# List walk of a graph kernel: one ready word per step for PE, loaded eight at a time

## The chip, the cores and the metric

The kernel runs on one core of a Trainium2 chip. The time is that of one execution on the device, in microseconds (us), as the median of several runs. PE is TensorE (matrix products; PEld its weight loads, PEq its instruction sequencer), DVE is VectorE, ACT is ScalarE, POOL is GpSimd, SP is SyncE, which issues DMA transfers.

## The reference, cut to what matters

A graph of 3125 nodes with 256 values each and 53125 edges (`src` to `dst`, a loop edge per node among them) goes through four layers, each followed by a residual sum and a layer norm:

```python
x = norm(x + edge_mlp(x, edge_attr, src, dst))   # per edge: tanh MLP on both ends, times a gate; mean by src
x = norm(x + gcn(x, src, dst))                   # two rounds of weighted neighbour sums
x = norm(x + sage(x, src, dst))                  # three rounds of neighbour means, two products each
x = norm(x + last(x, src, dst))                  # one linear layer, neighbour mean
```

From the second layer on, each neighbour sum is a product with the matrix that counts the edges between two nodes. This matrix and the sums of the first layer are built in the stage that the change touches.

## The kernel before, in words

Nodes are padded to 3200 = 128 x 25 and edges to 53248 = 416 x 128. The program has these stages, each a block with its own instruction list per engine and a barrier behind it.

1. *Tables* (up to about 108 us). PE multiplies the nodes by the first weights, 25 tiles; beside this DVE sorts the edges into 125 buckets (25 residues of the source by 5 blocks of targets) and writes the tables of the list walk: `table(k)`, six pieces, each from a product on PE into a row of 272 steps. Two pieces give `first_key` and `turn_words` (DVE's), two give `step_row` (SP's: where a step's rows begin), two give `step_bits` (PE's).
2. *Edge loop* (to about 1730 us): the tanh MLP for 4 x 128 edges per group; each edge's result is scattered to its place in `msgs`, sorted by bucket.
3. *List walk* (about 1730 to 2214 us, lines 1011 to 1295): 544 steps over `msgs`, 128 sorted edges each. A bucket has some four steps.
4. *Layers* two to four (to the end): `add_tile` (L986) multiplies parts of the count matrix, read back from memory into `ring`, by the node values.

A step of the list walk runs over four engines. SP loads the 128 rows of a step into one of 16 buffers (L1044). DVE compares them with running numbers and writes two masks, `at_dst` (L1097) and `at_src` (L1103), into one of 8 buffers, and counts `s_hot` up. PE waits for `s_hot`, multiplies the masks with one another in two halves of 320 columns (L1135: the counts of the bucket) and `at_src` with the rows (L1139: the sums of the sources, 257 columns), and counts `s_step` up. All of this accumulates in PSUM: the counts of three buckets in turn (`bC`), the sums of two residues in turn (`bS`). ACT waits for a bucket's last step, copies its counts out (L1266), clears them (L1268, counted in `s_turns`, for which DVE waits ahead of `at_src` three buckets later) and writes them to `counts`; behind the last bucket of a residue it copies the sums (L1273), clears them (L1275), and with POOL normalises 128 nodes.

Where a step accumulates differs from step to step, so PE's sequencer reads it from a table. PE loops 17 times over 32 steps. A pass begins with one load of four words into registers (L1126); a word holds the codes of eight steps, three bits each: a shift by 3u gives the code, the shift by 1 and `& 3` the place among three counts, `& 1` the side of the sums (L1131, L1132). From them come three register addresses, two for the counts and one for the sums. Register instructions, loads into registers and branches run on the sequencer, one after the other, between the instructions that it hands to PE.

After the walk the same block goes on with `ahead` on PE (L1144): the products of layer two for which all is there, into the banks `psum[0]` to `psum[4]`, after `s_turns` tells that all buckets are cleared.

Of the kernel before, what the change touches and what calls it, by code (L numbers as in the profile page):

```python
# [28 lines left out]
T = 25  # L29
# [15 lines left out]
B = 5  # L45
# [13 lines left out]
CODES, CODE = 8, 8  # L59
# [40 lines left out]
def build(nc, xT, x, src_col, dst_col, edge_T, W0, b0, W1, b1, W2b, Wg, gW, gb1, gb2, Wl, bl, Wr, W3, b3, out):  # L100
    ctx = ExitStack()
    with ctx:
# [33 lines left out]
        step_bits = T_buf[0:1, BW + 2 * NST:BW + 2 * NST + NST // CODES].bitcast(I32)  # L136
        turn_words = T_buf[0:1, BW + 3 * NST - NST // 4:BW + 3 * NST].bitcast(I32)
        ends = T_buf[0:1, BW + 3 * NST:BW + 3 * NST + BK].bitcast(I32).rearrange("p (a b) -> p a b", b=B)

        with ExitStack() as ec:  # L140
# [20 lines left out]
            with ExitStack() as sc:  # L161
                def ssb(name, shape, dt=F32):
                    return sb(name, shape, dt, sc)
# [30 lines left out]
                powers, marked = ssb("powers", [1, NST]), ssb("marked", [1, NST])  # L194
                bits_f = ssb("bits_f", [1, NST // CODES])
# [165 lines left out]
                def _(v):  # L361
# [5 lines left out]
                    for u in range(CODES):  # L367
                        ch.note(v.memset(powers[:].rearrange("p (k u) -> p k u", u=CODES)[:, :, u:u + 1],
                                         float(CODE ** u)))
# [12 lines left out]
                    for j, weight in ((2, 2.0), (3, 2.0), (4, -4.0)):  # L382
                        ch.link(v.scalar_tensor_tensor(sign[:], turned[:, j:j + 1], weight, sign[:], ALU.mult, ALU.add))
# [102 lines left out]
                    def table(k):  # L486

                        what, half = k // 2, k % 2
                        cols = slice(half * NH, (half + 1) * NH)
                        got = psum[7][0:1, 0:NH]  # L490
                        v.wait_ge(s_tab, k + 1)
                        if what == 0:
                            ch.note(v.tensor_tensor(marked[0:1, cols], got, fours[0:1, cols], ALU.mult))
                            v.tensor_scalar(first_key[:, cols], psum[7][:, 0:NH], float(P), None, ALU.mult
                                            ).then_inc(s_tev, 1)
                            ch.settle()
                            at = slice(half * NH // 4, (half + 1) * NH // 4)
                            ch.link(v.tensor_reduce(words_f[0:1, at],
                                                    marked[0:1, cols].rearrange("p (k u) -> p k u", u=4),
                                                    mybir.AxisListType.X, ALU.add))  # L500
                            ch.note(v.tensor_copy(turn_words[0:1, at], words_f[0:1, at]))
                        elif what == 1:
                            v.scalar_tensor_tensor(row_f[0:1, cols], iota_s[0:1, cols], float(C), got,
                                                   ALU.mult, ALU.add).then_inc(s_tev, 1)
                            v.wait_ge(s_tev, k + 1)
                            v.tensor_scalar(step_row[0:1, cols], row_f[0:1, cols], float(EP), None, ALU.min)
                        else:
                            v.tensor_tensor(marked[0:1, cols], got, powers[0:1, cols], ALU.mult).then_inc(s_tev, 1)
                            v.wait_ge(s_tev, k + 1)
                            at = slice(half * NH // CODES, (half + 1) * NH // CODES)  # L510
                            ch.link(v.tensor_reduce(bits_f[0:1, at],
                                                    marked[0:1, cols].rearrange("p (k u) -> p k u", u=CODES),
                                                    mybir.AxisListType.X, ALU.add))
                            v.tensor_copy(step_bits[0:1, at], bits_f[0:1, at])
# [489 lines left out]
        with ExitStack() as pc:  # L1004
# [33 lines left out]
            bC, bS = bank[:, 0:3 * CW], bank[:, 3 * CW:4 * CW]  # L1038
# [72 lines left out]
            def _(pe):  # L1111
# [11 lines left out]

                def body(it):
                    words = LOADS // CODES
                    _, bits = nc.values_load_multi_w_load_instructions(  # L1126
                        step_bits[0:1, bass.ds(it * words, words)], engines=[pe.engine], min_val=0,
                        max_val=CODE ** CODES - 1, skip_runtime_bounds_check_because="a word holds CODES codes")
                    for u in range(LOADS):
                        i = it * LOADS + u  # L1130
                        code = bits[u // CODES] >> (3 * (u % CODES))  # L1131
                        at, at_sum = ((code >> 1) & 3) * CW, (code & 1) * 512  # L1132
                        pe.wait_ge(s_hot, i + 1)
                        for half in range(2):
                            pe.matmul(bank[:, half * 512:half * 512 + 3 * CW + 512][:, bass.ds(at, NW)],  # L1135
# [3 lines left out]
                        pe.matmul(bS[:, bass.ds(at_sum, SW)], at_src[:, u % HOTS], rows[:, u % RS, 0:SW],  # L1139
# [4 lines left out]
                def ahead(dt):  # L1144

                    pe.wait_ge(s_turns, BK + 3)
                    for u in range(EARLY):
# [49 lines left out]
            def _(act):  # L1197
# [56 lines left out]
                def body(a, z):  # L1254
# [4 lines left out]
                    for b in range(B):  # L1259
# [11 lines left out]
                        if b == B - 1:  # L1271
                            wait(act, s_y, a - 1)
                            act.copy(spare[:, z], bS[:, z * 512:z * 512 + SW]).then_inc(s_sums, 1)  # L1273
                            act.wait_ge(s_sums, a + 1)
                            act.copy(bS[:, z * 512:z * 512 + SW], none[:, 0:SW])  # L1275
# [504 lines left out]
```

## Time and profile before

| | us |
|---|---|
| median of 3 runs | 3161.79 (3161.46 to 3161.83) |
| the profiled execution | 3161.76 |
| its span | 3159.9 |
| PE busy | 3066.6 (97%) |
| DVE busy | 2164.0 (68%) |
| ACT busy | 1540.1 (49%) |
| POOL busy | 1339.1 (42%) |

"Busy" counts an engine's own instructions; register, branch, semaphore and DMA-issuing instructions don't count, though they take time on a sequencer. In the rows below, "PEldq" and "SPq" are such instructions. A row of a group ends with the engine's idle time just before the group's instructions and what ended most of it; "issue" there means that the engine waited for nothing that the profile shows, only for its next instruction to be given out. `x544` is a count. Products on PE are pipelined, so two that overlap are both counted as busy.

### The profile page before, as it was taken

The page shows a single profiled execution, that of the slowest core. Times are in us where ns is not written, and L with a number is a line of the kernel's source. Part 1 is how long each engine was busy: PE and PEld are TensorE (multiplying, and loading weights), DVE is VectorE, ACT ScalarE, POOL GpSimd, SP SyncE. Part 2 cuts the span into 40 slices and gives each one's busy share as a digit, 9 for nine tenths or more (in the row PEclk, how much of TensorE's full clock was granted, in tenths as well). Part 3 has the DMA queues.
Part 4 walks back from the last instruction along what each step waited for, and adds up shares of the span by engine and source line. Part 5 has one row for each costly group of instructions (what it writes and reads, how often), then busy time and mean ns, then how long its engine had stood idle before and what let it go on. Part 6 is the DMA issues. An engine that isn't in the chain of part 4 may idle for free. (4 is left out here: it accounts for less than half of the span.)

```text
span 3159.9 us, 62941 instructions
## 1 busy us (share of the span) xinstructions
PE 3066.6 (97%) x16984; PEld 2402.4 (76%) x16985; DVE 2164.0 (68%) x5603; ACT 1540.1 (49%) x3079; POOL 1339.1 (42%) x1428
## 2 busy tenths in 40 slices
PE   7699999999999999999998999999999999999989
PEld 6588888888888888888887555555777788888777
DVE  7688888888888888888886777776355433335534
ACT  2366666666666666666664677773011110111255
POOL 2577777777777777777773111110100100000000
PEclk9899999999999999999999999999999999999999
DMA  4555555555555555555553888886767788888766
GB/s 155 162 166 160 166 164 164 164 163 162 164 164 164 164 163 165 163 164 164 165 161 96 272 262 258 261 255 208 235 198 202 212 271 258 252 248 272 215 133 131
DMA packets 378491, 605.66 MB, mean 192 GB/s; under 512 B 123777, under 2 KB 231258, under 8 KB 378394
## 3 DMA queue, kind: packets, MB, share of 16 engines
q1 hardware_dynamic: 262048, 300.42, 31.9%
q0 software_dynamic: 90352, 255.51, 28.8%
q10 hardware_dynamic: 25994, 48.53, 4.2%
q8 instruction: 49, 0.80, 0.1%
q14 instruction: 48, 0.39, 0.0%
HBM read 493.97 MB, written 130.80 MB: 198 GB/s over the span
## 5 line engine op out<-in xcount | busy, mean ns | idle before, releaser
L986 PE MATMUL bank<-parts,ring 128*128 128x512 f32 x2500 | 633.5, 402 | 3.4 <-PEq L1004 1.7
L986 PEld LDWEIGHTS bank<-parts,ring 128*128 128x128 f32 x2500 | 458.8, 188 | 111.5 <-issue 16.0
L628 POOL DMA_INDIRECT msgs<-rows_out,sidx x416 | 410.4, 987 | 152.1 <-issue 95.3
L621 POOL DMA_INDIRECT p_in<-p_tab,gidx x416 | 400.4, 962 | 139.7 <-issue 100.2
L621 POOL DMA_INDIRECT q_in<-q_tab,gidx x416 | 397.8, 956 | 126.7 <-issue 124.9
L683 PE MATMUL bank<-hidden1h,w1h 128*108 128x512 f32 x936 | 407.0, 435 | 2.2 <-DVE hidden2l L871 2.2
L683 PE MATMUL bank<-w2h,hidden2h 108*128 108x256 f32 x1248 | 401.4, 322 | 0.0
L1139 PE MATMUL bank<-R_buf,at_src 128*128 128x257 f32 x1088 | 377.3, 428 | 0.0
L684 PE MATMUL bank<-hidden1l,w1h 128*108 128x512 f32 x936 | 369.0, 394 | 0.0
L685 PE MATMUL bank<-hidden1h,w1l 128*108 128x512 f32 x936 | 367.6, 393 | 0.0
L790 ACT ACTIVATE hidden2h<-bank,b1c 108x512 fp32r<-108x512 f32 (+1 forms) x312 | 214.5, 688 | 297.2 <-PE bank L699 297.2
L685 PE MATMUL bank<-w2h,hidden2l 108*128 108x256 f32 x1248 | 351.0, 281 | 0.0
L684 PE MATMUL bank<-w2l,hidden2h 108*128 108x256 f32 x1248 | 350.8, 281 | 0.0
L871 DVE TENSOR_TENSOR hidden2l<-bank,hidden2h 108x512 fp32r<-108x512 f32 (+1 forms) x312 | 215.7, 691 | 117.8 <-ACT bank L793 107.4
L776 ACT ACTIVATE hidden1h<-bank 128x512 fp32r<-128x512 f32 x416 | 246.5, 593 | 55.8 <-PE bank L677 55.8
L802 ACT COPY R_buf<-bank 128x256 f32<-128x256 f32 x416 | 155.7, 374 | 209.7 <-PE bank L716 203.5
L677 PE MATMUL bank<-ident,R_buf 128*128 128x128 f32 x1664 | 235.7, 274 | 19.9 <-DVE R_buf L841 12.3
L683 PEld LDWEIGHTS bank<-w2h,hidden2h 108*128 108x128 f32 x1248 | 235.2, 188 | 21.3 <-DVE rows_out L910 11.8
L1395 POOL DMA_DIRECT2D counts_b<-counts x25 | 20.3, 812 | 544.0 <-PE bank L986 474.5
L1135 PE MATMUL bank<-at_dst,at_src 128*128 128x320 bf16 x1088 | 237.6, 300 | 12.9 <-DVE at_src L1103 10.5
L1097 DVE TENSOR_SCALAR at_dst<-iota_h,R_buf 128x640 bf16<-128x640 f16 x544 | 212.8, 391 | 52.4 <-PE bank L1139 31.4
L778 ACT ACTIVATE bank<-bank 128x512 f32<-128x512 f32 x416 | 242.1, 582 | 13.2
(260 smaller groups left out, 5900.0 us busy)
## 6 DMA issues: line engine op xcount, KB each, us to landing
ring<-counts SPq DMA_DIRECT2D x500, 320.0 KB, 4.8
R_buf<-msgs SPq DMA_DIRECT2D x544, 130.0 KB, 2.9
counts<-cells ACTq DMA_DIRECT2D x125, 320.0 KB, 3.2
eT<-in_edge_T SPq DMA_DIRECT2D x104, 256.0 KB, 2.9
counts_b<-counts POOLq DMA_DIRECT2D x25, 800.0 KB, 8.2
p_in<-p_tab,gidx POOLq DMA_INDIRECT x416, 3.2
q_in<-q_tab,gidx POOLq DMA_INDIRECT x416, 3.2
msgs<-rows_out,sidx POOLq DMA_INDIRECT x416, 2.7
```

What stands on the lines that cost most here:

```text
L621: pool.indirect_dma_start(out=rows_in[:, z, c], out_offset=None, in_=tab[:], in_offset=bass.IndirectOffsetOnAxis(ap=gidx[:, z, which, c:c ...
L628: pool.indirect_dma_start(out=msgs[:], in_=rows_out[:, z, c], in_offset=None, out_offset=bass.IndirectOffsetOnAxis(ap=sidx[:, z, c:c + 1], ...
L677: mm = pe.transpose(bT[c % 2][:, k * C:(k + 1) * C], pre1[:, z, c, k * P:(k + 1) * P], ident[:])
L683: pe.matmul(out, lh.bitcast(F32R), rh.bitcast(F32R), start=first, stop=False)
L684: pe.matmul(out, lh.bitcast(F32R), rl.bitcast(F32R), start=False, stop=False)
L685: return pe.matmul(out, ll.bitcast(F32R), rh.bitcast(F32R), start=False, stop=last)
L776: act.activation(hidden1h[:, z, :, e].bitcast(F32R), src, ACT.Tanh).then_inc(s_hi1, 1)
L778: act.activation(src, src, ACT.Tanh).then_inc(s_th1, 1)
L871: v.tensor_tensor(hidden2l[0:rows_m, z, m].bitcast(F32R), bH[m % 2][0:rows_m, :], hidden2h[0:rows_m, z, m], ALU.subtract).then_inc(s_lo2, 1)
L986: mm = pe.matmul(psum[i].rearrange("p (w c) -> p w c", w=2), ring[:, m % SLOTS, i * P:(i + 1) * P].bitcast(dt), parts[sides(k)[0]][:, :, a ...
L1135: pe.matmul(bank[:, half * 512:half * 512 + 3 * CW + 512][:, bass.ds(at, NW)], at_src[:, u % HOTS].bitcast(BF16)[:, 1:2 * P:2], at_dst[:, ...
L1139: pe.matmul(bS[:, bass.ds(at_sum, SW)], at_src[:, u % HOTS], rows[:, u % RS, 0:SW], start=False, stop=False, skip_group_check=True).then_i ...
```

## The change

The table of PE gets a word per step. DVE writes into it (place + 1) x 1024, plus 4096 for the second side of the sums: a product on PE gives 4 x side + place, and one instruction adds 1 and multiplies by 1024. The powers of eight, the product with them, the sum over eight steps and its copy go. PE takes the place with `& 3072`, already the distance in PSUM columns, and the side with `>> 12`. For that the sums move to the first two banks and the counts behind them. PE's loop keeps its 17 passes of 32 steps, and loads eight words at every eighth step. Since `ahead` uses the banks in which the sums now lie, it also waits for the last copy of the sums (`s_sums`), and ACT no longer clears the sums after their last two uses.

```diff
-CODES, CODE = 8, 8
+PLACE, SIDE = 1024, 4096
...
-        step_bits = T_buf[0:1, BW + 2 * NST:BW + 2 * NST + NST // CODES].bitcast(I32)
-        turn_words = T_buf[0:1, BW + 3 * NST - NST // 4:BW + 3 * NST].bitcast(I32)
+        places = T_buf[0:1, BW + 2 * NST:BW + 3 * NST].bitcast(I32)
+        turn_words = T_buf[0:1, BW + 3 * NST:BW + 3 * NST + NST // 4].bitcast(I32)
...
-                    for u in range(CODES):
-                        ch.note(v.memset(powers[:].rearrange("p (k u) -> p k u", u=CODES)[:, :, u:u + 1],
-                                         float(CODE ** u)))
...
-                            v.tensor_tensor(marked[0:1, cols], got, powers[0:1, cols], ALU.mult).then_inc(s_tev, 1)
-                            v.wait_ge(s_tev, k + 1)
-                            at = slice(half * NH // CODES, (half + 1) * NH // CODES)
-                            ch.link(v.tensor_reduce(bits_f[0:1, at],
-                                                    marked[0:1, cols].rearrange("p (k u) -> p k u", u=CODES),
-                                                    mybir.AxisListType.X, ALU.add))
-                            v.tensor_copy(step_bits[0:1, at], bits_f[0:1, at])
+                            v.tensor_scalar(places[0:1, cols], got, 1.0, float(PLACE), ALU.add, ALU.mult
+                                            ).then_inc(s_tev, 1)
...
-            bC, bS = bank[:, 0:3 * CW], bank[:, 3 * CW:4 * CW]
+            bC, bS = bank[:, CW:4 * CW], bank[:, 0:CW]
...
+                def load(k):
+                    _, words = nc.values_load_multi_w_load_instructions(
+                        places[0:1, bass.ds(8 * k, 8)], engines=[pe.engine], min_val=0, max_val=SIDE + 3 * PLACE,
+                        skip_runtime_bounds_check_because="one of three places and one of two sides")
+                    return words
+
                 def body(it):
-                    words = LOADS // CODES
-                    _, bits = nc.values_load_multi_w_load_instructions(
-                        step_bits[0:1, bass.ds(it * words, words)], engines=[pe.engine], min_val=0,
-                        max_val=CODE ** CODES - 1, skip_runtime_bounds_check_because="a word holds CODES codes")
                     for u in range(LOADS):
                         i = it * LOADS + u
-                        code = bits[u // CODES] >> (3 * (u % CODES))
-                        at, at_sum = ((code >> 1) & 3) * CW, (code & 1) * 512
+                        if u % 8 == 0:
+                            words = load(it * (LOADS // 8) + u // 8)
+                        word = words[u % 8]
+                        at, at_sum = word & (3 * PLACE), (word >> 12) * 512
                         pe.wait_ge(s_hot, i + 1)
                         for half in range(2):
-                            pe.matmul(bank[:, half * 512:half * 512 + 3 * CW + 512][:, bass.ds(at, NW)],
+                            pe.matmul(bank[:, half * 512:3 * CW + (half + 1) * 512][:, bass.ds(at, NW)],
...
-                        pe.matmul(bS[:, bass.ds(at_sum, SW)], at_src[:, u % HOTS], rows[:, u % RS, 0:SW],
+                        pe.matmul(bank[:, bass.ds(at_sum, SW)], at_src[:, u % HOTS], rows[:, u % RS, 0:SW],
...
                     pe.wait_ge(s_turns, BK + 3)
+                    pe.wait_ge(s_sums, T)
...
-                            act.wait_ge(s_sums, a + 1)
-                            act.copy(bS[:, z * 512:z * 512 + SW], none[:, 0:SW])
+                            if a + 2 < T:
+                                act.wait_ge(s_sums, a + 1)
+                                act.copy(bS[:, z * 512:z * 512 + SW], none[:, 0:SW])
```

## Rows read from the trace of the kernel before

**Rows 1.** Windows: the whole walk, and a dense part of it; columns in the first line.
```profile
core 0: us, PE busy (x) PEld busy (x) DVE busy (x) ACT busy (x) POOL busy (x), PEclk, DMA share, GB/s
1737.15:2204.68 467.53, 455.83 (x2176) 268.09 (x2176) 358.38 (x1085) 295.38 (x656) 61.36 (x96) 1.00 0.84 256
1745.00:1800.00 55.00, 53.59 (x257) 31.35 (x256) 40.65 (x127) 35.24 (x76) 6.21 (x10) 1.00 0.88 273
```

**Rows 2.** Groups by line in the walk: count, busy us, mean ns, idle before, its releasers.
```profile
L1135 PE MATMUL bank<-at_dst,at_src 128*128 128x320 bf16 x1088 | 237.6, 300 | 12.9 <-DVE at_src L1103 10.5 <-issue 2.5
L1097 DVE TENSOR_SCALAR at_dst<-iota_h,R_buf 128x640 bf16<-128x640 f16 x544 | 212.8, 391 | 52.4 <-PE bank L1139 31.4 <-DMA R_buf<-msgs 5.5 <-issue 0.8
L1103 DVE TENSOR_SCALAR at_src<-T_buf,R_buf 128x128 f32<-128x128 f32 x544 | 198.5, 365 | 51.6 <-ACT bank L1268 50.4 <-issue 0.2
...
L1135 PEld LDWEIGHTS bank<-at_dst,at_src 128*128 128x128 bf16 x1088 | 105.6, 97 | 127.1 <-issue 104.5
```

**Rows 3.** Waits of SP's queue in the walk: us in all, times, longest.
```profile
SPq L1044 <- PE bank L1139: 89.1, 341, 0.4
```

**Rows 4.** Single lines, PE's sequencer: count, ns min/median/max, first and last start.
```profile
L1135 PEldq FUSED_REGOPS  x1564: 46/46/113, 1737.1 to 2203.6; - x196
L1135 PEldq ALU_OP  x612: 36/36/41, 1736.9 to 2203.4; - x153
...
L1139 PEldq ALU_OP  x544: 32/32/32, 1737.3 to 2203.8; - x182
L1139 PEldq FUSED_REGOPS  x544: 60/60/60, 1737.4 to 2203.9; - x182
...
L1126 PEldq TENSOR_LOAD <-T_buf x17: 329/335/981, 1736.2 to 2177.1; - x17
...
L1141 PEldq COMPARE_BRANCH  x17: 76/208/239, 1763.8 to 2204.1; - x17
```

**Rows 5.** Order of time, PE's weight loads: start, us, line, idle before.
```profile
1894.01 0.22 PEld L1135 LDWEIGHTS bank<-at_dst,at_src 128*128 128x128 bf16 x2 [0.16 <-issue]
1894.36 0.30 PEld L1139 LDWEIGHTS bank<-R_buf,at_src 128*128 128x128 f32 x2
1894.78 0.22 PEld L1135 LDWEIGHTS bank<-at_dst,at_src 128*128 128x128 bf16 x2
...
1895.61 0.22 PEld L1135 LDWEIGHTS bank<-at_dst,at_src 128*128 128x128 bf16 x2 [0.18 <-issue]
...
1929.61 0.27 PEld L1135 LDWEIGHTS bank<-at_dst,at_src 128*128 128x128 bf16 x2 [1.00 <-issue]
```

**Rows 6.** Single lines, loads of 1, 8, 16 and 5 words into registers.
```profile
L1157 PEldq TENSOR_LOAD <-many x1: 318/318/318, 2204.2 to 2204.2; - x1
...
L1091 DVEq TENSOR_LOAD <-T_buf x17: 602/855/1184, 1735.1 to 2171.6; - x17
...
L1047 SPq TENSOR_LOAD <-T_buf x34: 969/1226/1764, 1730.7 to 2178.3; - x34
...
L1256 ACTq TENSOR_LOAD <-T_buf x25: 749/1662/2223, 1736.0 to 2145.9; - x25
```

**Rows 7.** Order of time, PE's products early in the walk: start, us, line.
```profile
1741.43 0.43 PE L1135 MATMUL bank<-at_dst,at_src 128*128 128x320 bf16 x2
...
1742.84 0.43 PE L1135 MATMUL bank<-at_dst,at_src 128*128 128x320 bf16 x2
```

**Rows 8.** Order of time, ACT behind the last step of the walk.
```profile
2205.44 0.70 ACT L1268 COPY bank<-none 128x640 f32<-128x640 f32 x1
...
2206.07 0.37 ACT L1273 COPY spare<-bank 128x257 f32<-128x257 f32 x1
```

**Rows 9.** Order of time at the tables' end; and landing of the stores (L229).
```profile
106.19 0.43 SPq L229 DMA_DIRECT2D q_tab<-q_out  x1
...
107.91 0.17 DVE L514 CAST T_buf<-bits_f 1x34 int32<-1x34 f32 x1
...
DMA to landing us min/median/max: 1.9/2.1/4.4
```

More of the change, by code:

```diff
@@ L135, in build @@
         step_row = T_buf[0:1, BW + NST:BW + 2 * NST].bitcast(I32)
-        step_bits = T_buf[0:1, BW + 2 * NST:BW + 2 * NST + NST // CODES].bitcast(I32)
-        turn_words = T_buf[0:1, BW + 3 * NST - NST // 4:BW + 3 * NST].bitcast(I32)
-        ends = T_buf[0:1, BW + 3 * NST:BW + 3 * NST + BK].bitcast(I32).rearrange("p (a b) -> p a b", b=B)
+        places = T_buf[0:1, BW + 2 * NST:BW + 3 * NST].bitcast(I32)
+        turn_words = T_buf[0:1, BW + 3 * NST:BW + 3 * NST + NST // 4].bitcast(I32)
+        ends = T_buf[0:1, BW + 13 * NST // 4:BW + 13 * NST // 4 + BK].bitcast(I32).rearrange("p (a b) -> p a b", b=B)
         with ExitStack() as ec:
@@ L193, in build @@
                 row_f = ssb("row_f", [1, NST])
-                powers, marked = ssb("powers", [1, NST]), ssb("marked", [1, NST])
-                bits_f = ssb("bits_f", [1, NST // CODES])
+                marked = ssb("marked", [1, NST])
                 fours, words_f = ssb("fours", [1, NST]), ssb("words_f", [1, NST // 4])
@@ L381, in _ @@
                     ch.link(v.tensor_tensor(sign[:], turned[:, 0:1], turned[:, 1:2], ALU.subtract))
-                    for j, weight in ((2, 2.0), (3, 2.0), (4, -4.0)):
+                    ch.link(v.scalar_tensor_tensor(sign[:], sign[:], float(SIDE // PLACE), turned[:, 2:3],
+                                                   ALU.mult, ALU.add))
+                    for j, weight in ((3, 1.0), (4, -2.0)):
                         ch.link(v.scalar_tensor_tensor(sign[:], turned[:, j:j + 1], weight, sign[:], ALU.mult, ALU.add))
```

## The prediction

> **What bounds the kernel now.** I read the busy lines of the page first, then the chain of waits, then the stretch of the list walk by windows, groups, waits and single instructions. The chain that ended last goes back only to 2230.6 us, behind the stage that changes, so it can't say what the walk costs; but from the walk's end on PE hardly pauses, so what the walk gives or takes shifts the end one for one. The walk lasts 467.5 us for 544 steps, 0.859 us each, at a full granted clock [rows 1]. PE looks busy in 456 of these, yet the groups show weight loads that stand idle 127 us before the count products, 104.5 us of it ended by "issue": PE's own sequencer had not yet given out the instruction. The wait for DVE's masks is 10.5 us in all [rows 2]. DVE in turn waits 31.4 us for PE and 50.4 us for ACT, and SP waits 89.1 us for PE [rows 2, 3]: all have slack against PE.
>
> So the sequencer is the bound, and its work per step can be read. The counts in [rows 4] tell what is issued: on the line of the count products 1564 fused register instructions (two addresses in each of 544 steps, and a fused shift in seven steps of eight, 476) and 612 plain ones (a mask in each step, a plain shift in one of eight, 68); on the line of the sum product one mask and one fused address per step; besides, one addition per step for the wait. In [rows 5] a step whose word needs the plain shift lasts 0.77 us (1894.01 to 1894.78), the next, with the fused shift, 0.83 us. From the sum's first weight load to the next count load, 0.42 us (1894.36 to 1894.78), lie addition, shift, mask and address, 36+36+36+46 = 154 ns by [rows 4], so each instruction takes its duration plus about 0.065 us, the issue of the products included. Check: seven instructions with a fused shift of about 0.10 last 0.355 + 7 x 0.068 = 0.83 us.
>
> At the turn of a pass the idle time before the load is 1.00 us where 0.16 is usual [rows 5]: 0.84 us for branch, address and load. A pass is then 28 x 0.83 + 4 x 0.77 + 0.84 = 27.2 us, 17 of them 462 us: only 5 us of the 467.5 are anything else.
>
> **The change, part by part.** *Decoding.* A word per step needs no shift before the mask: one instruction less. Place needs no multiplication, only an address; I price its fused instruction at today's 46 ns. The mask of the sum goes too, replaced by a shift that I expect to be merged into the sum's address instruction, since neighbouring shifts are merged today. That one then costs more than its 60 ns and less than the 113 ns of the costliest two-shift one [rows 4]; I take 90. The step becomes addition 36, mask 36, addresses 46 and 46, sum 90 = 254 ns, plus 5 x 0.07 = 0.604 us. If the shift stays by itself it is 36+36+46+46+36+60 = 260 ns, plus 6 x 0.07 = 0.68 us. Both stay in the range.
>
> *Loads.* The one load of four words per pass (median 0.335 us) becomes four loads of eight, at PE's sequencer with nothing beside them but the products already issued. Each brings an address instruction of 0.068 + 0.065 us and its own time d plus 0.06. The trace has no load of eight words on PE. Below it stand 0.318 for one word and 0.335 for four; above it, on other engines, 0.855 median and 1.18 at most for eight words on DVE, 1.23 median for sixteen on SP, 1.66 median and 2.22 at most for five on ACT [rows 4, 6]. A straight line from PE's four words to SP's sixteen gives 0.63 for eight. I take 0.70, between this estimate and DVE's median for the same eight words; 0.335 and 1.18 mark the range, ACT's figure is a rival. Branch and counter remain: 36 + 208 ns + 0.12 = 0.36 us per pass.
>
> *Sum.* A pass is 32 x 0.604 + 4 x (0.19 + 0.70) + 0.36 = 19.33 + 3.56 + 0.36 = 23.25 us; 17 passes make 395 us, 0.727 per step. Under this lies a second floor. When the queue was full, early in the walk, two steps took 1742.84 - 1741.43 = 1.41 us [rows 7]: 0.705 us per step for the products alone, 384 us in all. With the two floors 3% apart, and masks that come less far ahead than today, I add 13 us of waits (10.5 today): 408 us. The loads don't stop PE at once: the sequencer's 0.604 against 0.705 builds a lead of about 0.8 us in eight steps, which hides most of a load group of 0.89.
>
> *Hidden parts.* The eight small memsets and the shorter table work on DVE are before the first loop. DVE's last table write ends at 108.08, while the last table store, issued at 106.19 with a median landing of 2.1 us, lands about 108.3 and holds the stage's end [rows 9]; so up to 0.6 us of saved DVE work gives 0, and at most 0.6. The DMAs that the walk issues are the same ones in the same order.
>
> *The added wait.* PE's first products of the next stage wait for the sums' copy, which ends at 2206.44, 0.30 us behind the clear that they wait for now (2206.14) [rows 8]. Behind that wait stands all of PE. Cost 0.3 us. The dropped clear of 0.38 us follows that copy and frees ACT for the last normalisation, which PE doesn't need yet: 0.
>
> Gain: 467.5 - 408 - 0.3 = 59 us. The profiled execution took 3161.76 us (span 3159.9 and 1.9 around it), the median is 3161.79; the forecast is **3103 us**.
>
> **Rivals.**
> *B, the products bind.* If a load of eight words costs about what four do, a pass is 19.33 + 2.1 + 0.36 = 21.8 us, 0.68 per step, below the 0.705 of the products. Then 384 + 10.5 = 394 us and 3088 us in all. For it: one and four words differ by 17 ns on PE. Against it: eight on DVE cost 0.855.
>
> *C, the shift isn't merged.* 32 x 0.68 + 3.56 + 0.36 = 25.7 us per pass, 437 + 13 = 450 us, 3144 us. For it: a merged chain of a shift and multiplications occurs nowhere in the rows. Against it: the two neighbouring shifts of today are one instruction, and the whole of each address is.
>
> *D, the transfers bind.* The DMA engines are busy 0.84 of the walk [rows 1], 0.72 us per step, the same floor again. If 0.95 is the most that can be had, a step is 0.76 us: 413 + 13 = 426 us and 3120 us; by the denser stretch (0.88 at 0.855 us per step) 0.79 and 3138. For it: rows and counts would have to flow at 256 x 467.5 / 408 = 293 GB/s, where 273 stands in the dense stretch. Against it: DVE waits only 5.5 us for rows [rows 2], and sixteen buffers stand between.
>
> *E, slower: the loads eat the gain.* A load on PE's sequencer might stall as ACT's five words do, 1.66 us at the median [rows 6]. Then 19.33 + 4 x 1.85 + 0.36 = 27.1 us per pass, 461 + 13 = 474 us: 3168 us. It decides from d = 1.57, where a pass lasts (467.5 - 13)/17 = 26.7. Against it: PE's own load never took over 0.98 [rows 4].
> A rule of the Trainium skill speaks for this rival: Runtime: NRT & Kernel Launch, section Instruction fetch mechanics, holds that a load into registers costs some 200 ns per register, even in bulk. By it eight words are 1.6 us, an estimate, and the time would be 3164 us, no change; but PE's four words would be 0.8 us where the row has 0.335, so here the measurement decides.
>
> **How the numbers follow.** A measurement of this kernel can tell 0.2%, 6.3 us, from no change. Chances: forecast 0.58, B 0.14, C 0.13, D 0.09, E 0.06. The first four are faster, 0.94; of E, half is within 0.2% and half beyond: 0.03 and 0.03. The range goes from 3086 (B with little waiting) to 3142 (C's near half, D whole); left out are the best of B, 0.04, the worse half of C, 0.07, E, 0.06, and a little of the forecast's tails.
>
> **What would show it.** On the count line the fused instructions should drop to 1088 and the plain ones to 544; on the sum line none plain and 544 fused of about 90 ns (C: 544 plain, 60 ns). 68 loads on PE with a mean near 0.70 (B: 0.35; E: over 1.5). Steps of 0.60 to 0.71 us between loads; the idle time by "issue" collects ahead of every eighth step. The walk lasts about 408 us, and PE's first product after it waits for the sums' copy. The forecast is wrong if steps without a load stay above 0.75 us, or if PE's waits for DVE, or DVE's for rows, exceed 30 us.

## The result, and the profile after

The changed kernel takes 3104.62 us (median of four runs, 3102.57 to 3108.83) where the kernel before, run beside it, takes 3161.81: a ratio of 0.9819, with a 95% interval from 0.9802 to 0.9836. The forecast was 3103. Its profiled execution took 3104.97 us (span 3103.2), 56.8 less than that of before.

The lines of the code have moved a little: the count products are now L1132, the sum product L1136, the load L1118, the branch L1138; DVE's masks L1090 and L1096, ACT's clear L1266, SP's rows L1037. First the windows, whole walk and dense part, with the columns of [rows 1]:

```profile
1735.25:2149.25 414.00, 397.86 (x2176) 282.38 (x2176) 339.88 (x1084) 292.00 (x655) 62.73 (x96) 1.00 0.91 288
1745.00:1800.00 55.00, 53.68 (x300) 38.59 (x299) 46.74 (x151) 41.48 (x91) 8.06 (x13) 1.00 0.98 312
```

The walk went from 467.5 to 414.0 us, 0.761 per step. The other 3.3 us lie outside: the walk begins 1.9 earlier, and behind it another 1.35 are gone. Neither can be told from scatter: a repeat of the kernel before (below) began its walk at 1734.9 and not at 1737.15, and the stretch behind the walk took 955.2 us before, 954.0 after and 953.9 to 962.4 in the other runs of the changed kernel and its variants.

The groups by line in the walk, as [rows 2]:

```profile
L1136 PE MATMUL bank<-R_buf,at_src 128*128 128x257 f32 x1088 | 331.1, 386 | 0.0
L1132 PE MATMUL bank<-at_dst,at_src 128*128 128x320 bf16 x1088 | 237.9, 300 | 17.6 <-DVE at_src L1096 14.4 <-issue 2.6
L1090 DVE TENSOR_SCALAR at_dst<-iota_h,R_buf 128x640 bf16<-128x640 f16 x542 | 209.0, 386 | 26.0 <-PE bank L1136 20.1 <-DMA R_buf<-msgs 4.6 <-issue 0.3
L1096 DVE TENSOR_SCALAR at_src<-T_buf,R_buf 128x128 f32<-128x128 f32 x542 | 202.1, 373 | 43.1 <-ACT bank L1266 42.0 <-issue 0.3
L1132 PEld LDWEIGHTS bank<-at_dst,at_src 128*128 128x128 bf16 x1088 | 106.5, 98 | 110.6 <-issue 38.1
```

The idle time of the weight loads that "issue" ended fell from 104.5 to 38.1 us. PE waits 14.4 us for masks (10.5 before), DVE 4.6 us for rows (5.5): no other engine has become the bound. But the others have less time to spare, as the waits of SP's queue for PE tell (89.1 us in [rows 3]):

```profile
SPq L1037 <- PE bank L1136: 12.5, 37, 1.2
```

PE's sequencer, single lines, as [rows 4]:

```profile
L1132 PEldq FUSED_REGOPS  x1088: 37/44/56, 1735.2 to 2147.6; - x182
L1132 PEldq ALU_OP  x544: 36/36/36, 1735.1 to 2147.4; - x182
...
L1136 PEldq FUSED_REGOPS  x544: 78/78/103, 1735.4 to 2147.8; - x182
...
L1118 PEldq TENSOR_LOAD <-T_buf x68: 587/668/1627, 1734.1 to 2142.4; - x68
L1118 PEldq FUSED_REGOPS  x51: 69/69/79, 1740.1 to 2142.3; - x51
```

The instructions are the forecast's: two addresses (44 ns at the median, 46.5 on the mean) and one mask per step, and for the sum one fused instruction in which the shift is merged, 78 ns. The loads take 587 ns at least, 668 at the median, 1627 at most; the mean over the 68 is 0.862 us.

Where the rest of the waiting is, the order of time of PE's weight loads shows, as in [rows 5] (start, us, line, idle before):

```profile
1895.45 0.31 PEld L1132 LDWEIGHTS bank<-at_dst,at_src 128*128 128x128 bf16 x2
...
1896.16 0.31 PEld L1132 LDWEIGHTS bank<-at_dst,at_src 128*128 128x128 bf16 x2
...
1896.86 0.31 PEld L1132 LDWEIGHTS bank<-at_dst,at_src 128*128 128x128 bf16 x2
...
1897.57 0.31 PEld L1132 LDWEIGHTS bank<-at_dst,at_src 128*128 128x128 bf16 x2
...
1899.21 0.23 PEld L1132 LDWEIGHTS bank<-at_dst,at_src 128*128 128x128 bf16 x2 [0.97 <-issue]
```

Between two loads a step lasts 0.705 us, the products' own pace; at the eighth step PE runs dry, here for 0.97 us. The waits (us in all, times, longest) count 64 such stalls:

```profile
PEld bank L1132 <- issue: 38.1, 64, 1.9
```

How long the sequencer itself takes for a step, the starts of its additions for the wait (L1130, one per step) show; these are the eight between two of the loads:

```profile
L1130 PEldq ALU_OP  x8: 36/36/36, 1892.4 to 1896.7; - x8
```

Seven steps take 4.3 us, 0.61 each, while PE takes 0.705: the sequencer runs ahead between loads. Over the whole walk the steps with neither a load nor a branch take 0.616 us each where nothing disturbs them, and 0.618 on the mean of all 476. So the sequencer itself waits for some 1 us in the whole walk, and that PE waits for masks costs it nothing.

At the walk's end PE waits for the sums' copy, 1.86 us where it was 1.51 for the clear, so 0.35 us more. The order of time on PE:

```profile
2148.65 0.60 PE L1136 MATMUL bank<-R_buf,at_src 128*128 128x257 f32 x2
2151.10 1.63 PE L979 MATMUL bank<-parts,ring 128*128 128x512 f32 x6 [1.86 <-ACT spare L1271]
```

### The profile page after: what moved, and what is told of

It reads as the page before. It is cut to its first block and busy times, and to the rows that moved or that the text cites. A ratio compares the mean times of both kernels' runs of the same rounds, so it can differ in the third digit from the quotient of the medians.

```text
span 3103.2 us, 61940 instructions
## 1 busy us (share of the span) xinstructions
PE 3003.6 (97%) x16983; PEld 2413.1 (78%) x16985; DVE 2144.7 (69%) x5591; ACT 1536.6 (50%) x3077; POOL 1339.6 (43%) x1428
## 3 DMA queue, kind: packets, MB, share of 16 engines
q1 hardware_dynamic: 262048, 300.42, 32.2%
## 5 line engine op out<-in xcount | busy, mean ns | idle before, releaser
L621 POOL DMA_INDIRECT msgs<-rows_out,sidx x416 | 410.1, 986 | 152.1 <-issue 95.7
L676 PE MATMUL bank<-w2h,hidden2h 108*128 108x256 f32 x1248 | 401.5, 322 | 0.0
L1136 PE MATMUL bank<-R_buf,at_src 128*128 128x257 f32 x1088 | 331.1, 386 | 0.0
L1132 PE MATMUL bank<-at_dst,at_src 128*128 128x320 bf16 x1088 | 237.9, 300 | 17.6 <-DVE at_src L1096 14.4
L709 PE MATMUL bank<-wg,eT 128*128 128x256 f32 x832 | 248.2, 379 | 0.0
```

The source lines that it names most:

```text
L621: pool.indirect_dma_start(out=msgs[:], in_=rows_out[:, z, c], in_offset=None, out_offset=bass.IndirectOffsetOnAxis(ap=sidx[:, z, c:c + 1], ...
L676: pe.matmul(out, lh.bitcast(F32R), rh.bitcast(F32R), start=first, stop=False)
L709: pe.matmul(bO[c % 2][:, D:2 * D], eT[:, z, e], wg[:], start=True, stop=True).then_inc(s_L2, 1)
L1132: pe.matmul(bank[:, half * 512:3 * CW + (half + 1) * 512][:, bass.ds(at, NW)], at_src[:, u % HOTS].bitcast(BF16)[:, 1:2 * P:2], at_dst[:, ...
L1136: pe.matmul(bank[:, bass.ds(at_sum, SW)], at_src[:, u % HOTS], rows[:, u % RS, 0:SW], start=False, stop=False, skip_group_check=True).then ...
```

## The experiments

The theory, T: what decides is the time of PE's sequencer summed over everything that it does, loads included, with the products' 0.705 us per step as a floor, and each eight-word load costs more than forecast because work beside it makes it longer. Rivals: products or transfers bind already; a load hides behind products already given out; a load's length varies by itself.

The kernel before, run beside each kernel, took 3158.80 us beside the first two, the one with one more instruction and the one with thin rows; 3162.89 beside the loads with a reader, the old decoding with eights, the sixteen words and PE written out; and 3160.51 beside the other four. Where no ratio stands, a kernel ran once.

### What a load costs by itself

A first kernel put loads whose values nobody uses ahead of the walk, and one put such loads into the kernel before:

```diff
+                for turn in range(5):
+                    for n in (1, 2, 4, 8, 16):
+                        nc.values_load_multi_w_load_instructions(places[0:1, 32 * turn:32 * turn + n], engines=[pe.engine], ...
```

> The changed kernel with 25 more loads into PE's registers ahead of the walk, 1, 2, 4, 8 and 16 words in turn, five turns, while the other engines have little to do. It measures the price of a load by its words. Theory T: eight words cost about 0.59 us wherever nothing disturbs them (the shortest of the 68 loads in the changed kernel is 587 ns), and the long ones of the walk (up to 1627 ns) come from what the rest of the kernel does. Expected: 1 word 0.32, 2 and 4 words 0.33, 8 words 0.59, 16 words about 1.0 (SP's shortest was 0.97), each within 5%. Rival: the length varies by itself, then the loads of eight spread here too, 0.59 to over 1.0. The walk behind it is to stay at 414 us.

```diff
+                        if u in (8, 16, 24):
+                            nc.values_load_multi_w_load_instructions(step_row[0:1, bass.ds(it * LOADS + u, 8)], engines=[pe.engine], ...
```

> The kernel before, with three more loads of eight words into PE's registers per pass (51 in all, unused). It prices the load by itself under the old decoding, where the sequencer sets every step. Theory T: each costs its address instruction, 0.13, and 0.06 + 0.86, in all 1.05 us, all of it seen in the end: walk 467.5 + 53 = 521 us, 3215 us. Rival, a load is mostly hidden behind products already given out: walk 467 to 480 us.

Neither tells anything of its question: the traces hold 68 loads and 17 loads in the walk, none of the added ones, since loads without a reader were dropped from the program. What ran were the changed kernel (3100.94 us) and the kernel before (3158.80, the same as the kernel before itself beside it) once more, with walks of 411.0 and 467.5 us. As repeats they give the scatter: the mean load of the changed kernel was 0.80 us here and 0.86 in the first profile. What the first had expected of each length is tested by the third kernel below, what the second had expected by the old decoding with eights.

So the loads got a reader, a product of zeros whose address comes from the last word:

```diff
+                for turn in range(8):
+                    for n in (1, 2, 4, 8, 16):
+                        _, got = nc.values_load_multi_w_load_instructions(places[0:1, 32 * turn:32 * turn + n], ...
+                        pe.matmul(bank[:, 0:3 * CW + 512][:, bass.ds(got[-1] & (3 * PLACE), NW)], none_b[:, 0:P],
+                                  none_b[:, 0:NW], start=False, stop=False, skip_group_check=True)
```

> The changed kernel with 40 more loads into PE's registers ahead of the walk, 1, 2, 4, 8 and 16 words in turn, eight turns, each followed by a product of zeros whose address comes from the last word. While they run, rows and masks fill their buffers and then the other engines wait for PE, so at least the later turns have no work beside them. It measures the price of a load by its words. Theory T: eight words cost 0.59 us where nothing disturbs them (the shortest of the 68 loads in the changed kernel is 587 ns), and what is above comes from the other engines' work and the transfers of the walk. Expected in the later turns: 1 word 0.32, 2 and 4 words 0.33, 8 words 0.59, 16 words about 1.0 (SP's shortest was 0.97), each within 5%. Rival: the length varies by itself; then the loads of eight spread in the quiet turns too, 0.59 to over 1.0. The walk behind stays near 412 us.

One turn of five loads, 1, 2, 4, 8 and 16 words, each a single line of the trace (count, ns min/median/max, starts):

```profile
L1119 PEldq TENSOR_LOAD <-T_buf x1: 303/303/303, 1757.8 to 1757.8; - x1
L1119 PEldq TENSOR_LOAD <-T_buf x1: 547/547/547, 1758.4 to 1758.4; - x1
L1119 PEldq TENSOR_LOAD <-T_buf x1: 334/334/334, 1759.2 to 1759.2; - x1
L1119 PEldq TENSOR_LOAD <-T_buf x1: 590/590/590, 1759.8 to 1759.8; - x1
L1119 PEldq TENSOR_LOAD <-T_buf x1: 1106/1106/1106, 1760.7 to 1760.7; - x1
```

and the windows over this turn and the two behind it, columns as in [rows 1]:

```profile
1757.80:1771.50 13.70, 7.11 (x16) 1.64 (x16) 0.00 (x0) 0.00 (x0) 0.00 (x0) 0.50 0.00 0
```

DVE, ACT, POOL and the DMA engines do nothing in this stretch, and the seven turns after the first agree within 10 ns. So the length does not vary by itself: alone, eight words cost 0.59 us, and what the walk adds to that comes from the work beside it. Nor does the clock decide it: PE's granted clock was 0.50 here (the lower of its two levels, 1.2 GHz), to which it had fallen when PE stood idle between 1724 and 1728 us, and 1.00 (2.4 GHz) in the walk of the changed kernel, where the shortest load of eight took 0.587. The walk behind took 410.1 us, as expected. Two lines missed. Sixteen words took 1.10, not 1.0. And two words took longer than four. One word more costs 0.24 us, four words together cost 0.03 more than one, and each further four 0.26. It looks as if four words can be fetched in one go, and fewer go one by one.

### The same loads under the old decoding

The old decoding with four loads of eight words per pass in place of one of four; its table has four words per pass, so that only the first load of a pass begins at a multiple of four words:

```diff
-                    _, bits = nc.values_load_multi_w_load_instructions(
-                        step_bits[0:1, bass.ds(it * words, words)], engines=[pe.engine], min_val=0,
...
                     for u in range(LOADS):
+                        if u % CODES == 0:
+                            _, bits = nc.values_load_multi_w_load_instructions(
+                                eights[0:1, bass.ds(it * words + u // CODES, 8)], engines=[pe.engine], min_val=0,
...
-                        code = bits[u // CODES] >> (3 * (u % CODES))
+                        code = bits[0] >> (3 * (u % CODES))
```

> The kernel before with its old decoding, but four loads of eight words per pass in place of one of four words (only the first word of each is used). It prices the change's loads by themselves under a decoding that sets every step. Theory T: the sequencer's time counts whole: three loads more per pass, each 0.13 for the address, 0.06 and about 0.83 us, and the first longer by 0.4, so 17 x (3 x 1.02 + 0.4) = 59 us more: walk 526 us, time 3159 + 59 = 3218 us. Rival, a load hides behind products already given out: walk 467 to 485 us, under 3180.

It took 3299.45 us, with a walk of 604.2: 137 us more, not 59. The loads, one line of the trace:

```profile
L1129 PEldq TENSOR_LOAD <-T_buf x68: 595/2174/3640, 1734.8 to 2330.9; - x68
```

By their place in the pass, the 17 that begin at a multiple of four words took 0.60 us at least and 0.73 on the mean; the 51 others 1.93 at least and 2.40 on the mean. 1.93 is one word (0.30) and seven times 0.23: word by word. With these lengths the sum comes out: the loads take 68 x 1.98 - 17 x 0.44 = 127 us more, what stands around the 51 added ones (0.12 each, by the starts of the sequencer's instructions) 6 more, and the other steps 4 more (0.836 us each and not 0.829), 137 in all. Under a decoding that sets every step, the whole length of a load is paid, and the rival by which it hides is out.

That a load's start decides was then tried on the changed kernel, its table moved up by one word:

```diff
-        places = T_buf[0:1, BW + 2 * NST:BW + 3 * NST].bitcast(I32)
+        places = T_buf[0:1, BW + 2 * NST + 1:BW + 3 * NST + 1].bitcast(I32)
```

> The changed kernel with the table of places moved up by one word (the two tables behind it by four), so that no load of eight begins at a multiple of four words. In the run with old decoding, loads of eight that began elsewhere took 1.93 us at least and 2.3 to 2.4 on the mean, those that began at a multiple of four 0.60. Theory T (four words at a time where the start allows it, else word by word, and the sequencer's time counts): 8 x 0.592 + 0.09 + 0.19 + 2.4 = 7.4 us per eight steps, 0.93 per step, a walk of 500 to 515 us and about 3195, slower than the kernel before. Rival, the start does not matter and the long loads there had another cause: walk 414, 3103.

```profile
L1118 PEldq TENSOR_LOAD <-T_buf x68: 1932/2544/3825, 1734.4 to 2248.9; - x68
```

3214.59 us, against 3160.51 of the kernel before beside it, with a walk of 520.3, a little more than T's 500 to 515. The same change with its table one word further on is 54 us slower than no change. This is slower still than rival E's 3168, and it also explains the row on which that rival stood: ACT's five words of [rows 6] begin at multiples of five, and the seven of the 25 loads where that is a multiple of four are the seven shortest, 0.75 to 1.27 us; the other eighteen took 1.38 to 2.22.

The Trainium skill, Runtime: NRT & Kernel Launch, section Instruction fetch mechanics, puts a load into registers, there of the runtime's own, at some 200 ns per register even in bulk. The runs agree with it where words go one by one (0.24 us each, and 1.93 for eight); where a load begins at a multiple of four words they do not (0.59 for eight, 0.07 per word).

### Does the sequencer still decide?

One more register instruction per step, a mask that changes nothing:

```diff
-                        at, at_sum = word & (3 * PLACE), (word >> 12) * 512
+                        at, at_sum = (word & 8191) & (3 * PLACE), (word >> 12) * 512
```

> The changed kernel with one more register instruction in each step (a mask that changes nothing). Theory T: the sequencer's time still decides together with the products. A step's decoding rises from 0.59 to about 0.69 us, just below the products' 0.705, so no lead is built between two loads and each load is paid whole: 8 x 0.69 + 0.19 + 0.86 + 0.09 = 6.66 us per eight steps, 0.83 per step, a walk of about 453 us and 3144 us in all. Rival, the products (or the transfers) bind and the sequencer has room: walk 414, 3105 us.

```profile
L1132 PEldq ALU_OP  x1088: 32/34/36, 1735.7 to 2192.4; - x182
```

The row holds the 544 instructions more. The time was 3153.90, the walk 457.6, some 5 us over T's 453: 43.6 us more than the first profile of the changed kernel, with loads that were 68 x 0.08 = 5.4 us shorter. So an instruction of 34 ns costs 49 / 544 = 0.09 us. The starts of the additions between two loads, as above, say the same, seven steps in 4.9 us:

```profile
L1130 PEldq ALU_OP  x8: 36/36/36, 1891.3 to 1896.2; - x8
```

The products did not bind. The Trainium skill, Perfetto Trace Analysis, section Sequencer-only Instruction, holds that the profile shows of such an instruction only its execution, and not its decoding and what follows; the 0.056 us beyond the row's 34 ns agree with that.

The loads alone, shorter or fewer:

```diff
-                        places[0:1, bass.ds(8 * k, 8)], engines=[pe.engine], min_val=0, max_val=SIDE + 3 * PLACE,
+                        places[0:1, bass.ds(4 * k, 4)], engines=[pe.engine], min_val=0, max_val=SIDE + 3 * PLACE,
...
-                        if u % 8 == 0:
-                            words = load(it * (LOADS // 8) + u // 8)
-                        word = words[u % 8]
+                        if u % 4 == 0:
+                            words = load(it * (LOADS // 4) + u // 4)
+                        word = words[u % 4]
```

> The changed kernel with four words per load, eight loads per pass. Theory T: 0.592 + 0.01 + (0.19 + 0.41)/4 = 0.753 us of sequencer per step, above the products' 0.705, so there is no lead to hide in and all of it counts: walk 410 + about 5 = 415 to 420 us, no gain over eight words although each load is half as long (0.41: between 0.334 in the quiet run and 0.437, the mean of the loads of four in the kernel before). Rival, a load of 0.334 always hides behind the step already given out: walk 390 to 395.

```profile
L1118 PEldq TENSOR_LOAD <-T_buf x136: 327/334/1189, 1732.9 to 2159.8; - x136
```

3123.35 us, walk 429.8: not only no gain but 16 us lost, more than expected, although the median load takes 0.334. And with 16 in place of 8 in the same lines:

> The changed kernel with 16 words per load: two loads per pass in place of four. Sequencer: 0.592 + (0.19 + 1.3)/16 + 0.01 = 0.695 us per step (1.3 for a load is SP's median of the same size), just below the products' 0.705. Theory T with a lead that grows over sixteen steps to 1.8 us: nearly all of a load hides, walk 394 to 398 us, 3083 to 3087. Theory T with a lead of at most one step: of each load 1.3 + 0.19 - 0.7 = 0.8 us shows, 34 x 0.8 = 27 us: walk 411, as with eight words, 3101. Rival, a load costs in proportion to its words, or more for long ones (SP's longest took 1.9): walk above 415.

```profile
L1118 PEldq TENSOR_LOAD <-T_buf x34: 1102/1546/2861, 1732.9 to 2125.6; - x34
```

3099.32 us, ratio 0.9798 (0.9784 to 0.9811), walk 404.2: between the two forms of T (394 to 398 where the lead hides nearly all of a load, 411 where it hides one step's worth); why, the sum over all runs shows. The interval overlaps that of the change.

### Where the loads' extra time comes from

SP fetches only the two key columns of a row, 16 bytes in place of 1040; the sums of the sources are then made of old values:

```diff
-                    sp.dma_start(rows[:, u], msgs[bass.ds(at, P), :]).then_inc(s_row[u], 16)
+                    sp.dma_start(rows[:, u, D:RW], msgs[bass.ds(at, P), D:RW]).then_inc(s_row[u], 16)
```

> The changed kernel with SP's row transfers in the walk cut to the two key columns (16 bytes of a row in place of 1040); the 256 message values are not loaded, so the sums of the sources are made of old values. The number of transfers, of waits and of instructions stays. Theory T: the long loads into PE's registers (mean 0.86 us, shortest 0.59) come from the row transfers; without their bytes nearly all take 0.59, which hides behind the one step of products already given out, and the walk comes to the products' floor, 385 to 395 us (3078 to 3086). Rival 1, the loads' spread has another cause: their mean stays near 0.86 and the walk near 410. Rival 2, the transfers themselves were the bound of the walk: DVE's wait for rows (4.6 us in the changed kernel) has little to give, so by this rival the walk falls although the loads keep their mean.

```profile
1745.00:2125.00 380.00, 375.03 (x2073) 268.18 (x2072) 324.35 (x1040) 289.03 (x651) 62.99 (x96) 1.00 0.40 117
```

```profile
L1118 PEldq TENSOR_LOAD <-T_buf x68: 587/592/1078, 1732.4 to 2128.2; - x68
```

With the DMA share at 0.40 the median load falls to 592 ns, the longest to 1078 and the mean to 0.68: the bytes of the rows have a part in the length, as T says, but not all. 18 of the 68 still take over 0.65 us, 17 of them in the walk. The time was 3096.32, the walk 401.5, neither T's 385 to 395 nor the rival's 410.

What stands beside the long loads, the traces tell: a store of counts, which ACT issues once per bucket. In the run with thin rows every one of these 17 began 0.5 to 1.3 us behind the issue of a store, and not one of the short ones did. In the changed kernel 35 loads began 0.4 to 2.2 us behind one: 31 of them took over 0.65 us, and their mean was 1.10. Of the 33 others 3 did, with a mean of 0.61, although the DMA engines were as busy beside them (0.93 of the loads' first 0.59 us, against 0.94). The load behind which PE ran dry for 0.97 us above is one of the first kind (an order of time, and a single line):

```profile
1896.60 0.33 ACTq L1267 DMA_DIRECT2D counts<-cells  x1
L1118 PEldq TENSOR_LOAD <-T_buf x1: 1372/1372/1372, 1897.5 to 1897.5; - x1
```

With full rows a store also takes longer to land than with thin ones (KB each, median us to landing, the changed kernel first):

```profile
counts<-cells ACTq DMA_DIRECT2D x124, 320.0 KB, 3.7
counts<-cells ACTq DMA_DIRECT2D x124, 320.0 KB, 2.2
```

This fits rows that lengthen the loads by way of the stores. That the stores are the cause is not shown: no run left them out.

### What lies under the sequencer

PE's 17 passes written out, so that counter, branch and the addresses of the loads go:

```diff
-                with pe.Fori(0, NST // LOADS) as it:
+                for it in range(NST // LOADS):
                     body(it)
```

> The changed kernel with PE's loop of 17 passes written out: no counter, no branch, and the addresses of the loads and the values of the waits are constants. Per step the sequencer needs 0.59 - 0.10 = 0.49 us (no addition), per load 0.06 + 0.83 in place of 0.19 + 0.83: 8 x 0.49 + 0.89 = 4.8 us per eight steps where the products want 5.64. Theory T: with so much room the products bind and the loads hide: 544 x 0.705 = 384 + some 7 us of waits = 391 us of walk, 21 us less than the changed kernel (about 3080 on a chip where before takes 3159). Rival 1: the sequencer can't get more than about one step ahead of PE, whatever room it has; then of each load what is over 0.65 us still shows, on the mean of the 68 loads 0.27 us, 18 us: walk about 405, 3094. Rival 2: the longer instruction list has to be fetched, and PE waits for it: not below 412.

```profile
DVE at_dst L1090 <- DMA R_buf<-msgs: 28.1, 39, 3.9
PEld bank L1132 <- issue: 18.2, 27, 1.6
```

3098.65 us, ratio 0.9795 (0.9782 to 0.9809), walk 398.7: below 412, so a longer instruction list doesn't hold PE back, but not T's 391, and 6 us below the 405 of the rival with a lead of one step. The waits (us in all, times, longest; of the loads' line up to 2127 us) show what came in between: DVE now waits 28.1 us for rows, 4.6 in the changed kernel, and SP waits only 0.3 us for PE. It took two more runs to tell whether SP or its transfers were late. The first has four words per load beside the written-out loop (the edit of four words above):

> PE's loop written out, and four words per load. Sequencer: 0.49 + (0.06 + 0.41)/4 = 0.61 us per step, well under 0.705, and no load is longer than the one step that is always given out ahead. Theory T: PE's stalls by issue (18.6 us with eight words) go. But in that run SP waited only 0.3 us for PE and DVE 28.1 us for rows: the rows have become the next bound, so the walk stays at 393 to 398 us, 3092 to 3098 where before takes 3163. Rival, PE's loads were still all that held it: 386 to 389 us.

3101.67 us, ratio 0.9813 (0.9799 to 0.9826), walk 406.6, DVE's wait for rows 34.2 us: longer than expected, and not to be told from the change itself. The second also writes out SP's loop:

```diff
-                with sp.Fori(1, NST // RS) as it:
+                for it in range(1, NST // RS):
                     body(it, False)
```

> As the run before, and SP's loop over rows written out too: no counter, no branch, constant waits. It asks what makes the rows late once PE is fast. Theory T: SP's own sequencer (0.33 us per DMA issue, its waits and registers, a load of 16 words of 1.2 to 1.3 us and a branch per 16 steps, in all some 0.72 per step): with less of it the rows run ahead again, DVE's wait for rows falls under 10 us and the walk to 386 to 390 us, 3085 to 3090. Rival, the transfers themselves (the DMA engines are busy 0.94 of the time): SP gives them out earlier, they land later, and the walk stays at 393 to 398 us.

```profile
DVE at_src L1096 <- ACT bank L1266: 37.4, 40, 2.2
PEld bank L1132 <- issue: 15.3, 32, 1.4
DVE at_dst L1090 <- DMA R_buf<-msgs: 5.2, 5, 3.3
```

3090.41 us, ratio 0.9778 (0.9764 to 0.9791), walk 396.8. DVE's wait for rows is back at 5.2 us and SP waits 32.2 us for PE, with the DMA engines busy 0.95 of the time: it was SP's own sequencer that was late, not the transfers. This version is faster than both kernels; its interval lies below that of the change. The walk did not reach 386 to 390: stalls by "issue" remain, 15.3 us up to 2127 us and 17.1 in the whole walk. DVE's 37.4 us for ACT's clears are no more than in [rows 2] (50.4).

### The sum over all runs

"Sequencer" is added up from what the starts of its register instructions show in each form. With the new decoding a step takes 0.616 us, with one more instruction 0.707; a load adds its own length and 0.19, the end of a pass 0.40. With the old decoding a step takes 0.829 us (0.836 with eights), and 0.12 and 0.41 are added. Written out, a step takes some 0.52 us where it need not wait, and a load its length and 0.06.

| run | mean load, us | sequencer, us | walk, us | walk less the larger of sequencer and 384 |
|---|---|---|---|---|
| before | 0.44 | 468 | 467.5 | 0 |
| old decoding, eights | 1.98 | 605 | 604.2 | 0 |
| the change | 0.86 | 413 | 414.0 | 1 |
| table moved by a word | 2.45 | 521 | 520.3 | -1 |
| one more instruction | 0.78 | 458 | 457.6 | 0 |
| four words per load | 0.45 | 429 | 429.8 | 1 |
| sixteen words | 1.60 | 403 | 404.2 | 1 |
| thin rows | 0.68 | 401 | 401.5 | 0 |
| PE written out | 0.82 | 343 | 398.7 | 15 |
| the same, four words | 0.49 | 358 | 406.6 | 23 |
| PE and SP written out | 0.55 | 366 | 396.8 | 13 |

Over a range of 200 us the walk of every looped kernel is the sequencer's sum to within some 1 us: the sequencer works without a pause, so each load is paid whole, wherever PE stands meanwhile. Written out, the sum falls below the products' 384 us, and then other waits stand in the walk; the one that stands out is the one whose rows came latest.

The two steps of 0.616 and 0.707 also price an instruction, as an estimate: 0.091 us more, 0.032 of it the durations, leaves 0.059 beside each. Five of these and the 0.243 us of the durations leave 0.08 of a step for handing out its products. The same two numbers give 0.83 us for the old step with its seven instructions, where the starts show 0.829, and 0.52 for the four of the written-out loop.

## Why the prediction came out

*The bound.* Right: one instruction more per step cost 0.09 us per step, where the prediction takes 0.10, and the sum above holds in every looped run. In the kernel before, too, it is the whole of the walk: the prediction's 462 us left 5 for anything else, but its 0.83 and 0.77, read off two steps, make 0.823 on the mean, where all steps give 0.829, and the end of a pass with its load takes 0.97 on the mean and not 0.84.

*Decoding.* Right in its instructions, a little too cheap. The shift was merged, so rival C fell; the merged address took 78 ns and not 90, and the two others 46.5 on the mean, as priced. But what stands beside each of the five instructions is 0.075 us and not 0.07, as the handing out of the products is spread over fewer of them (by the estimate above): 0.616 per step and not 0.604, 6.5 us more.

*Loads.* This term was mis-sized. d was taken as 0.70 and was 0.862; with an address instruction that agreed (69 ns against 68), 68 x 0.16 = 11 us more. The line from four words to sixteen, 0.63, was close to what a load costs alone, 0.59; taken upward to 0.70, it was still short of what it costs beside the walk's transfers. DVE's median of 0.855 for the same eight words came nearer; those loads ran in the same walk. B, a load of eight at the price of four, is out: 0.59 against 0.33 even alone.

*Waits.* This term was wrong: 13 us forecast, some 1 us found on the sequencer, as PE's waits for masks (14.4 us) fall into time in which the sequencer works on. With the terms above, and 0.7 more at the passes' ends, 395 + 6.5 + 11 + 0.7 + 1 = 414. So terms that were 18 us too small met one that was 12 too large.

*That the lead hides most of a load group.* Not in the walk's length. Between loads the products set 0.705 per step and the sequencer gets ahead, as forecast; but a load group is 1.05 us and not 0.89, and the long ones reach 1.8, so PE still ran dry 64 times. As the sequencer never paused, every load counted whole, as the prediction's own sum of 395 has it; the 384 us of the products did not come in.

*Added wait, dropped clear, tables.* 0.35 us against 0.30; ACT goes straight on behind its last copy; the tables' end gave nothing that can be told from the scatter of the walk's start.

*D and E.* The transfers flowed at 288 GB/s, share 0.91, near the 293 that D's argument asked for, and did not bind. E was given little because PE's own loads were short, and that was right for this table. A price like E's does exist on PE, 1.93 to 3.8 us per load, one word further on: the prediction read ACT's row as a matter of the engine, and it was one of where a load begins.

That 3103 came so near is partly chance: the errors within the walk's sum offset each other down to 6 us too little, and 3.3 us outside it, of which nothing was forecast, went the other way.

## What to carry to other kernels

Where idle time is ended by "issue", read what a step takes on the sequencer from the starts of its register instructions, or add them up, each with its duration and some 0.06 us, beside 0.08 per step for the products here; add the loads whole. Where this is above the engine's own pace, as in the eight looped kernels, it is the loop's time. Below that pace an instruction saved earns little: PE written out took 70 us off the sequencer's sum and 15 off the walk. Let a table that is loaded into registers begin at a multiple of four words, and load it by multiples of four: eight words cost 0.59 us so, and 1.93 otherwise. Price such a load from one that ran beside the same traffic, not from one that ran alone (here the long ones stood behind stores of counts), and look at once for the queue that comes next; here it was SP's sequencer, and both loops written out, with four words per load, took 13 us more off.

## What the runs showed of the hardware that was not expected

A load of two words into PE's registers takes longer than one of four (547 and 334 ns). A load that begins off a multiple of four words goes one by one, some 0.24 us each. And with nothing else running a load is steady to a few ns, while beside the walk it takes up to 2.8 times as long (587 to 1627 ns). The long ones stand behind stores of counts: 31 of the 35 that began 0.4 to 2.2 us behind the issue of one, and 3 of the 33 others.
